# Sixteen-head window attention: mask added by TensorE, probabilities divided before they are turned, one half of the division on GpSimd

## What was changed

The attention of L1 gets a program of its own, `banded`, on each engine. The mask is added in PSUM by a bf16 product of the identity with the mask, 384 columns for each head, ahead of the scores; VectorE takes the maxima and ScalarE the exponentials straight from PSUM. The scores of the next unit of a chain wait for the exponentials of the present one. The probabilities are divided before they are turned: VectorE takes the reciprocals and divides the first head of the pair, GpSimd (tensor_tensor with a broadcast operand) the second. The product with v has v as the weights and writes one head into each half of the partitions, so that it comes out turned; VectorE copies it to SBUF, and the stage that turned the heads ahead of `wo` is gone. The rest of the diff declares semaphores and buffers and renumbers `ao_rows`.

```diff
-        masked_s = [[zb[0][c][:].rearrange("p a b -> p (a b)")[:, 0:2 * P].rearrange("p (e x) -> p e x", e=2),
-                     zb[1][c][:].rearrange("p a b -> p (a b)").rearrange("p (e x) -> p e x", e=2)] for c in CH]
+        aoT = [att[c][:].rearrange("p t (a q) -> p (t a) q", q=T) for c in CH]
...
+            setup.done(v.tensor_copy(band_b[:, 0:P], w("causal")))
+            setup.done(v.tensor_copy(band_b[:, P:3 * P], w_pair))
...
+                        for s in range(8):
+                            for c in CH:
+                                pool.wait_ge(l1_inverse, nth(s, c))
+                                for t, (at, wd) in enumerate(((0, P), (P, T))):
+                                    x = pr[c][:, 3 * P + at:3 * P + at + wd]
+                                    q = nc.gpsimd.tensor_tensor(x, x, rr[c][:, 2 * t + 1:2 * t + 2].to_broadcast([P, wd]),
+                                                                ALU.mult)
+                                q.then_inc(l1_upper, 1)
...
-                    early_scores = first == STEP["L1"]
-                    if early_scores and s + 1 < count:
-                        pe.wait_ge(at_bias, nth(first + s, c))
-                        scores(s + 1, c)
                     pe.wait_ge(at_probs, nth(first + s, c))
                     for x in range(heads * len(bl)):
...
+            def banded(count):
+                def scores(s, c):
+                    for e in range(2):
+                        mm(bank(c, e)[:, 0:3 * P], ident_b[:], band_b[:], start=True, stop=False)
+                    for t in TILES:
+                        at, wd = (0, P) if t == 0 else (P, T)
+                        for e in range(2):
+                            r = slice(D * e, D * e + D)
+                            last = mm(bank(c, e)[:, at:at + wd], qT[c][r, s, t * P:(t + 1) * P], kT[c][r, e, 0:wd],
+                                      start=False, stop=(t == 1))
+                    last.then_inc(at_scores, 1)
+                def probs_turned(s, c):
+                    pe.wait_ge(l1_divided, nth(s, c))
+                    for x in range(6):
+                        if x == 3:
+                            pe.wait_ge(l1_upper, nth(s, c))
+                        if x == 4 and s > 0:
+                            pe.wait_ge(at_out, nth(s - 1, c))
+                        last = turn(ps[:, 4 * c + 2 + x // 4, (x % 4) * P:(x % 4 + 1) * P],
+                                    pr[c][:, x * P:(x + 1) * P])
+                    last.then_inc(at_turned, 1)
+                def values(s, c):
+                    pe.wait_ge(at_probsT, nth(s, c))
+                    for kt_ in TILES:
+                        for e in range(2):
+                            x = 3 * e + 2 * kt_
+                            last = mm(bank(c, 3)[D * e:D * e + D, T + kt_ * P:2 * T], vv[c][:, kt_, :],
+                                      prT[c][:, x * P:(x + 2 - kt_) * P], start=(kt_ == 0), stop=(kt_ == 1))
+                    last.then_inc(at_av, 1)
+                def rows_out(c, steps, t):
+                    for s in steps:
+                        last = mm(bank(c, 0)[:, 3 * P + t * D:3 * P + (t + 1) * D], aoT[c][:, s, t * P:(t + 1) * P],
+                                  w("L1_wo")[:, s * D:(s + 1) * D], start=(s == 0), stop=(s == count - 1))
+                    return last
+                for c in CH:
+                    pe.wait_ge(qT_ready, nth(1, c))
+                    scores(0, c)
+                for u in range(2 * count):
+                    s, c = u // 2, u % 2
+                    if s + 1 < count:
+                        pe.wait_ge(at_probs, nth(s, c))
+                        scores(s + 1, c)
+                    probs_turned(s, c)
+                    if u > 0:
+                        values((u - 1) // 2, (u - 1) % 2)
+                pe.wait_ge(at_out, nth(count - 2, 0))
+                rows_out(0, range(count - 1), 0)
+                values(count - 1, 1)
+                for c in CH:
+                    pe.wait_ge(at_out, nth(count - 1, c))
+                    if c == 0:
+                        rows_out(c, range(count - 1, count), 0)
+                    else:
+                        rows_out(c, range(count), 0)
+                    rows_out(c, range(count), 1).then_inc(ao_rows, 1)
...
-                attention(STEP["L1"], 8, qT_ready, 1,
-                          lambda s, c, e, t: qT[c][D * e:D * e + D, s, t * P:(t + 1) * P],
-                          lambda s, c, e: kT[c][D * e:D * e + D, e, :],
-                          lambda s, c, e, kt_: vv[c][:, kt_, :], 2, False, None, D)
-                for t in TILES:
-                    for c in CH:
-                        pe.wait_ge(at_out, nth(STEP["L1"] + 7, c))
-                        if t == 1:
-                            pe.wait_ge(ao_ready, nth(0, c))
-                        for hp in range(8):
-                            last = turn(ps[:, 4 * c + hp // 4, (hp % 4) * P:(hp % 4 + 1) * P],
-                                        att[c][:, t, hp * P:(hp + 1) * P])
-                        last.then_inc(ao_turned, 1)
-                for t in TILES:
-                    for c in CH:
-                        pe.wait_ge(ao_ready, nth(t, c))
-                        for hp in range(8):
-                            last = mm(bank(c, 2)[:, t * D:(t + 1) * D], qT[c][:, hp, t * P:(t + 1) * P],
-                                      w("L1_wo")[:, hp * D:(hp + 1) * D], start=(hp == 0), stop=(hp == 7))
-                        last.then_inc(ao_rows, 1)
+                banded(8)
...
-            def attention(first, count, heads, full, scale, masked=False):
+            def banded(count):
+                def copy_turned(s, c):
+                    act.wait_ge(at_turned, nth(s, c))
+                    a(prT[c][:], ps[:, 4 * c + 2:4 * c + 4, :].rearrange("p a b -> p (a b)")[:, 0:6 * P],
+                      ACT.Copy).then_inc(at_probsT, 1)
+                for u in range(2 * count):
+                    s, c = u // 2, u % 2
+                    act.wait_ge(at_bias, nth(s, c))
+                    for e in range(2):
+                        for t in TILES:
+                            at, wd = (0, P) if t == 0 else (P, T)
+                            last = a(pr[c][:, 3 * P * e + at:3 * P * e + at + wd], bank(c, e)[:, at:at + wd], ACT.Exp,
+                                     bias=nb[c][:, 2 * t + e:2 * t + e + 1],
+                                     scale=exs[c][:, t, 2 * s + e:2 * s + e + 1],
+                                     accum_out=rs[c][:, s % 2, 2 * t + e:2 * t + e + 1])
+                    last.then_inc(at_probs, 1)
+                    if u > 0:
+                        copy_turned((u - 1) // 2, (u - 1) % 2)
+                copy_turned(count - 1, 1)
...
-                            src = masked_s[c][t][:, e, :] if masked else bank(c, e)[:, at:at + wd]
-                            last = a(pr[c][:, x:x + wd], src, ACT.Exp,
+                            last = a(pr[c][:, x:x + wd], bank(c, e)[:, at:at + wd], ACT.Exp,
...
-                attention(STEP["L1"], 8, 2, False,
-                          lambda s, c, e, t: exs[c][:, t, 2 * s + e:2 * s + e + 1], masked=True)
-                for t in TILES:
-                    for c in CH:
-                        act.wait_ge(ao_turned, nth(t, c))
-                        a(qT[c][:, :, t * P:(t + 1) * P], banks2(c, 0).rearrange("p a (b q) -> p (a b) q", q=P),
-                          ACT.Copy).then_inc(ao_ready, 1)
+                banded(8)
...
+                def banded(count):
                     def bias(s, c):
-                        if first == STEP["L1"] and s == 0:
+                        if s == 0:
                             dve.wait_ge(scales_ready, 3 + c)
-                        if first == STEP["L1"] and s == 2:
+                        if s == 2:
                             dve.wait_ge(scales_ready, 6 + 2 * c)
+                        dve.wait_ge(at_scores, nth(s, c))
+                        for t, (at, wd) in enumerate(((0, P), (P, T))):
+                            last[c] = done(v.tensor_reduce(mx[c][:, 2 * t:2 * t + 2], ps[:, 4 * c:4 * c + 2, at:at + wd],
+                                                           AX.X, ALU.max))
+                        after(last[c])
+                        v.scalar_tensor_tensor(tv(nb[c][:]), tv(mx[c][:]), -1.0, exs[c][:, :, 2 * s:2 * s + 2],
+                                               ALU.mult, ALU.mult).then_inc(at_bias, 1)
+                    def divide(s, c):
+                        dve.wait_ge(at_probs, nth(s, c))
+                        v.reciprocal(rr[c][:, 0:4], rs[c][:, s % 2]).then_inc(l1_inverse, 1)
+                        dve.wait_ge(l1_inverse, nth(s, c))
+                        for t, (at, wd) in enumerate(((0, P), (P, T))):
+                            x = pr[c][:, at:at + wd]
```

(67 more changed lines are left out.)

## The computation

```python
def _L1_attn_ref(x, wq, wkv, wo, q_norm_w, k_norm_w):
...
    q = _rmsnorm(_rope(q), q_norm_w)
    k = _rmsnorm(_rope(k), k_norm_w)
    rows = jnp.arange(Tx)[:, None]
    cols = jnp.arange(Tx)[None, :]
    mask = (cols <= rows) & (rows - cols <= WINDOW)
...
    h = h + _L1_attn_ref(_layernorm(h, axis=-1), L1_attn_wq, L1_attn_wkv, L1_attn_wo, L1_attn_q_norm_w, L1_attn_k_norm_w)
```

## Baseline

| | |
|---|---|
| time, median of 3 | 1474.29 us (1472.58 to 1475.81) |
| the profiled execution: time, span | 1468.32 us, 1466.3 us |
| TensorE matmul (PE) busy | 1269.3 us (87%) |
| TensorE weight load (PEld) busy | 1019.9 us (70%) |
| VectorE (DVE) busy | 830.9 us (57%) |
| ScalarE (ACT) busy | 540.4 us (37%) |
| GpSimd (POOL) busy | 162.1 us (11%) |
| mean granted TensorE clock | 0.901 |

### Profiler output for the unedited kernel

How to read it: one execution, slowest core, us unless ns; L and a number is a source line. 1 busy time by engine, 2 the same in 40 slices (tenths; PEclk the granted TensorE clock), 3 DMA queues, 4 the chain that set the end, 5 groups by cost and what they waited for, 6 DMA issues and landing times.

```text
span 1466.3 us, 23049 instructions
## 1 busy us (share of the span) xinstructions
PE 1269.3 (87%) x8745; PEld 1019.9 (70%) x8745; DVE 830.9 (57%) x2968; ACT 540.4 (37%) x1427; POOL 162.1 (11%) x159
## 2 busy tenths in 40 slices
PE   3789879998989879989898978999898987999988
PEld 2568658767777748866776856876767865876776
DVE  5866597344536588344354669544462659833544
ACT  0003369212422449321441428620442336921143
POOL 1000150001000050000000033000100015000100
PEclk9889899998899979988798999988889988997879
DMA  6000000000000000000000000000000000000000
GB/s 177 1 1 1 1 1 1 1 1 1 1 2 1 2 0 1 2 1 0 1 1 2 2 1 1 1 0 1 1 1 3 1 1 1 1 1 1 0 1 15
DMA packets 3619, 8.59 MB, mean 6 GB/s; under 512 B 2658, under 2 KB 2979, under 8 KB 3180
## 3 DMA queue, kind: packets, MB, share of 16 engines
q1 hardware_dynamic: 3500, 7.02, 1.8%
HBM read 6.50 MB, written 0.52 MB: 5 GB/s over the span
## 4 chain that ended last, share of the span: by engine, by line
PE 65%; DVE 25%; issue 4%; ACT 3%; POOL 2%; DMA 1%; DVEq 0%; SPq 0%; POOLq 0%
PE ps L360 50%; PE ps L364 15%; DVE sm L1499 2%; POOL rstd L317 2%; ACT pr L824 2%; DVE qT L1503 1%; DVE att L1503 1%; DVE mx L1179 1%; DVE att L1292 1%; DVE qT L987 1%; DMA pack_early<-in_early 1%; DVE parts L1072 1%; DVE kk L1311 1%; DVE qT L985 1%; DVE sm L1293 1%
## 5 line engine op out<-in xcount | busy, mean ns | idle before, releaser
L360 PE MATMUL ps<-pack_early 128*128 128x128 f32 x1440 | 214.7, 318 | 19.9 <-issue 14.6
L360 PEld LDWEIGHTS ps<-pack_early 128*128 128x128 f32 x1440 | 207.7, 232 | 25.3 <-issue 22.1
L317 POOL TENSOR_TENSOR rstd<-st,half 128x2 f32<-128x2 f32 x96 | 68.8, 733 | 1150.8 <-DVE st L1079 1004.3
L360 PE MATMUL ps<-pack_late,xT 128*128 128x340 f32 (+6 forms) x608 | 168.7, 429 | 8.7 <-DVE sm L1294 3.4
L360 PEld LDWEIGHTS ps<-pack_late,xT 128*128 128x128 f32 (+1 forms) x608 | 106.3, 212 | 66.2 <-issue 22.3
L799 ACT ACTIVATE xT<-ps 64x256 f32<-64x256 f32 (+1 forms) x80 | 29.1, 378 | 328.0 <-PE ps L364 327.6
L824 ACT ACTIVATE pr<-zb,nb,exs 128x128 f32<-128x128 f32 (+1 forms) x256 | 137.7, 547 | 13.0 <-DVE nb L1185 12.6
L360 PE MATMUL ps<-vv,prT 128*128 128x64 f32 x880 | 117.8, 290 | 0.0
L360 PEld LDWEIGHTS ps<-vv,prT 128*128 128x128 f32 x880 | 115.3, 210 | 0.7 <-ACT prT L813 0.3
L364 PE MATMUL ps<-pack_early,pr 128*128 128x128 f32 x536 | 89.7, 300 | 21.3 <-ACT pr L824 19.1
L1267 DVE TENSOR_TENSOR zb<-xn,prob 128x512 f32<-128x512 f32 x128 | 81.5, 689 | 33.5 <-PE ps L364 33.1
(11 more groups left out here) (275 smaller groups left out, 2056.9 us busy)
## 6 DMA issues: line engine op xcount, KB each, us to landing
pack_late<-in_late SPq DMA_DIRECT2D x1, 2752.0 KB
pack_late<-in_late SPq DMA_DIRECT2D x1, 1116.5 KB
pack_early<-in_early SPq DMA_DIRECT2D x1, 704.5 KB
pack_early<-in_early SPq DMA_DIRECT2D x1, 544.0 KB
att<-in_ids SPq DMA_DIRECT2D x1, 512.0 KB
tower_out<-pack_early SPq DMA_DIRECT2D x1, 512.0 KB, 3.9
vecs<-in_vecs SPq DMA_DIRECT2D x1, 224.0 KB
pack_late<-in_late SPq DMA_DIRECT2D x1, 186.9 KB
```

Of the source, the lines that this page charges most:

```text
L317: nc.gpsimd.tensor_tensor(rstd[c][:, 0:2], st[c][:, 2, 0:2], half[:, 0:1].to_broadcast([P, 2]), ALU.pow).then_inc(rstd_ready, 1)
L360: return nc.tensor.matmul(o, l, r, start=start, stop=stop, **k)
```

## Expected

It took GpSimd's division to bound the kernel, by a late start and a ring of 3.1 to 3.2 us a unit. Per pass +4.3 +2.6 -4.9 = +2.0 us, four passes +8: 1482 us, range 1460 to 1503.

## Timing with the edit

The edit cost 2.7% of the run time.

The changed kernel takes 1513.12 us (median; 1508.14 to 1518.71), the kernel before 1473.67 us. The ratio is 1.0267, 95% interval 1.0229 to 1.0305: the change makes the program slower by some 39 us. The profiled execution has a span of 1510.7 us, 44.4 more than before.

A forecast was written before the change was run, and what follows sets the result against it.

The forecast's parts named there:

- the ring: Steady units: from VectorE's reciprocal to its next one, 3.1 to 3.2 us, 0.2 above 2.94; over 13 units 2.6 us.
- the stop at the start: First unit's fourth block: TensorE waits for GpSimd, busy with inverse roots until 551.6; 4.3 us lost a pass.
- GpSimd's 1.2 us: GpSimd's division in the ring: 384 columns a unit cost 0.9 us, with the start of two instructions an estimated 1.15 us.
- The end: End of the stage: no turning of heads (4.1 us), shorter product and early last start (some 0.8 us); gains 4.9 us a pass.
- The sum: The stage in one pass: +4.3 +2.6 -4.9 = +2.0 us; four passes +8 us.
- The prediction's way to a faster kernel: GpSimd divides in 0.9 us, ring falls under TensorE's 2.75 us a unit; -3.2 us a pass, 1461 us; chance of faster 0.32.

## Looking back

### Why the prediction was wrong

The prediction gave 1482 us, slower, with a range up to 1503; the kernel took 1513.12 us, and 1473.67 us before. It was right on the direction and well short on the size. The unit below is the work on one pair of heads of one chain, sixteen a pass; the stage is the attention of L1 in one pass.

The main cause of the slowdown: GpSimd's division of the second head holds up VectorE's division of the first, which goes from 0.56 us to 1.16 us, and that division lies in a ring that sets the unit, now 3.49 us instead of 2.94. The ring: reciprocal, division, turning, product with v, VectorE's copy of the values, and then the next unit's reciprocal, which VectorE takes only behind that copy. With the same stage, but both heads divided by VectorE, the unit is 3.00 us and the program takes 1476.19 us, 1.0025 times the time before, where the change takes 1.0267 times. That kernel is also without the stop at the start (below), so nearly the whole loss is the hand-over of one half to GpSimd, by these two ways.

Point by point, for the second pass, where the stage went from 66.0 to 74.0 us:

- **The unit: mis-sized, and the step that failed.** The prediction saw the ring and gave it 3.1 to 3.2 us: 0.2 more than before over 13 units, 2.6 us. It let GpSimd's 1.2 us be the division, and three turnings behind it, since the first three blocks were to be turned while GpSimd worked. The trace shows the first half later than the second. From one copy to the next: 0.34 to the reciprocal (595.42 to 595.76), 0.21 to the division, 1.21 until the turning begins (597.18), 0.81 for six blocks, 0.92 for the values up to the copy (598.91), 3.49 us in all. Thirteen units give 13 x 0.55 = 7.1 us. GpSimd itself was even quicker than forecast, 0.97 us instead of 1.15; the prediction asked what VectorE does to GpSimd, and not the reverse.
- **Two things are needed for the longer unit, and either one removed ends nearly all of it.** With VectorE's half left out, the slow division is gone and the unit is 3.01 us (one execution, 1491.33 us). With the copy of the values put behind the next division, VectorE's division still takes 1.16 us, but the ring is open: the unit is 2.89 us, and the program takes 1479.63 us.
- **The stop at the start: right.** GpSimd is still at its inverse roots when the stage begins, and until they end TensorE stands at the first unit's fourth block. The scores made in the third unit begin 15.6 us behind the start of the long roots, 11.7 before: 3.9 us lost, forecast 4.3. With the first two units' second heads divided by VectorE instead, the stage was 5.3 to 6.6 us shorter in three of the four passes.
- **The end of the units: left out.** Of the 12.8 us by which the last turning ends later, 1.8 remain behind 3.9 and 7.1. The last two units have no scores to make: before, they are shorter for it, 2.55 and 2.45 us instead of 2.94 (from 587.38 to 589.93 and 592.38), while the ring holds both at 3.49 (the last from 618.91 to 622.40). That is 0.9 us. About as much comes from the order within a unit: from the start of the scores to that of the values it is 2.7 us, 1.6 before, which counts once. Neither was in the sum.
- **The end: right.** Without the stage that turned the heads, the end is 4.8 us shorter, forecast 4.9.
- **The sum.** 3.9 + 7.1 + 1.8 - 4.8 = 8.0 us in this pass, where the prediction had 4.3 + 2.6 - 4.9 = 2.0. Over four passes the stage grew by 40.2 us instead of 8: the other three passes lost 9.9, 13.4 and 8.9 us, the 13.4 with the granted clock at 0.50 in two stretches of 4 us of the changed kernel.

The prediction's way to a faster kernel, a unit of 2.75 us by TensorE's own work, was not reached in any run: with the ring open the unit is 2.89 us, with no wait in TensorE's rows nor in ScalarE's.

The Trainium skill bears on the failed step: SBUF — State Buffer, section Who interferes with whom, says that a VectorE instruction in a two-port mode and a GpSimd instruction use the same pair of ports, and that "Whoever issues first gets the shared pair for the whole instruction; the other fully blocks". The trace agrees in that one of the two is held until the other is done: VectorE's two divisions end at 597.13, 0.15 us behind GpSimd's two. But the rows overlap: the two pairs together take 1.16 us, where one behind the other they would take 0.56 + 0.97 = 1.53 us. Nor does the trace bear out the order: VectorE's row begins 0.04 us ahead of GpSimd's, and it is VectorE that is held, while GpSimd takes 0.97 us in either case. Whether the start of a row is the moment that counts, no run here shows.

Open: why the program with VectorE dividing both heads isn't faster than before. Its stage is 10.3 us shorter over four passes in its profile; of that 6.4 us is given back in the next stretch, where in the second pass the granted clock had a mean of 0.65 over 4 us while before it stayed at 1.00. That the clock costs these 6.4 us is argued from the rows, and what makes it fall there wasn't tried.

### What to carry to other kernels

Before work is split between VectorE and GpSimd, ask what each half costs while the other runs: here VectorE's half took 0.56 us alone and 1.16 us beside GpSimd's, where VectorE alone did both halves in 1.02 us. In a pipeline of in-order engines look for the ring, and see which instruction merely stands in it by program order: moving one copy behind the next division took 0.6 us off each unit. Look at the ends of a loop too, where work that hid a wait is missing. An engine that is called in at the start of a stage must also be free then; its last work of the stage before counts.

### What was not expected of the hardware

VectorE's in-place division (tensor_scalar, f32 in SBUF) of 128 and 256 columns takes 0.56 us alone and beside GpSimd's `pow` on 12 columns, and 1.16 us beside GpSimd's multiplication of the same size. GpSimd's pair takes 0.97 us with VectorE's division beside it and without.

The granted clock can undo what a stage has gained: in one pass with the first two units' second heads divided by VectorE, it went to 0.50 (1.2 GHz) at the end of the units, in 4 us in which TensorE was busy for 2.0 us, and the stage took 79.1 us instead of the 68 to 71 us of the other passes. Two of those had as little work there and kept 1.00, so what makes the clock fall stays open.
